# Repacking the pair products of a DLRM tower: one store as they lie, a tile packed by group, and other head steps

### Which function is being tuned?

```python
e = stack([tbl_f[ids[:, f]] for f in range(26)], axis=1)        # 2048 x 26 x 64
x = layer_norm(r_dense_t @ Wd.T, gd, bd)                        # 2048 x 128
y = layer_norm(einsum('bnd,ed->bne', e, Ws), gs, bs)
y = layer_norm(einsum('bne,pn->bep', y, Wsi), gsi, bsi)         # 2048 x 128 x 32
T = concatenate([x[:, None, :], swapaxes(y, 1, 2)], axis=1)     # 2048 x 33 x 128
Z = einsum('bnd,bmd->bnm', T, T)
z = layer_norm(Z[:, TRIL_I, TRIL_J] @ Wl.T, gl, bl)             # 528 pairs -> 512, of which 384 are kept
h = concatenate([z * (arange(512) < 384), r_dense_t], axis=1)
h = maximum(h @ W_top1 + b_top1, 0)                             # H1 = 512
h = maximum(h @ W_top2 + b_top2, 0)                             # H2 = 256
return h @ W_top3                                               # 2048 x 1
```

### What does the change do?

The pairs of a block are stored by one DMA, in the order in which they lie on their partitions, where four DMAs turned them. `packed` is laid out by group, `[P, 4, STEPS, UNIT]`, and filled by nine loads of four or five columns and two of single ones; the columns of step 4 have moved to step 0. The splitting into high and low parts turns the order back. The wide layer takes its high parts first and waits for the low parts later. Head steps come one slot earlier. For the last block, the dense part of H1 runs ahead of the wide layer, and eight matmuls into an unused place follow that layer. H2, its activation and the output wait half by half.

```diff
-STRIPS = [(1, 0, 4, 0, 0), (5, 4, 4, 0, 31), (9, 8, 4, 0, 58), (13, 12, 4, 0, 81), (17, 16, 4, 0, 100),
-          (21, 20, 4, 0, 115)]
-STRIPS += [(25, 24 + n, 1, LAST, 65 + 7 * n) for n in range(4)] + [(29, 28 + n, 1, LAST, 97 + 3 * n) for n in range(4)]
+STRIPS = [(1, 0, 4, 1, 0), (5, 4, 4, 1, 31), (29, 28, 4, 1, 58), (9, 8, 5, 0, 65), (24, 23, 5, 0, 88),
+          (14, 13, 5, 0, 97), (19, 18, 5, 0, 115)]
...
-CUTS = {31: (16, 15), 23: (15, 8), 19: (15, 4)}
+CUTS = {31: (16, 15), 23: (12, 11)}
...
-        packed = sb("packed", [P, STEPS, HALF])
+        packed = sb("packed", [P, 4, STEPS, UNIT])
...
+        def room(k):
+
+            flat = spill[k % 2].rearrange("q p n -> (q p n)")[0:P * ITEMS * UNIT]
+            return flat.rearrange("(j p q n) -> j p q n", j=4, p=PROJ, q=ITEMS)
+
+        def store_pairs(eng, k):
+            eng.dma_start(room(k).rearrange("j p q n -> (j p) q n"), pairs[k % 2]).then_inc(spilled, 16)
+
+        def load_pieces(eng, k):
+
+            for p0, n, q0, nq, step0, row0 in PIECES:
+                eng.dma_start(packed[row0:row0 + n, :, step0:step0 + nq, :].rearrange("p j s n -> p j (s n)"),
+                              room(k)[:, p0:p0 + n, 1 + q0:1 + q0 + nq, :].rearrange("j p q n -> p j (q n)")
+                              ).then_inc(repacked, 16)
+
+        def load_columns(eng, k):
+
+            for row0, q in COLUMNS:
+                eng.dma_start(packed[row0:row0 + PROJ, :, LAST, :],
+                              room(k)[:, :, q, :].rearrange("j p n -> p j n")).then_inc(repacked, 16)
...
-                room = spill[k % 2, :, :, 0:HALF]
-                for j in range(4):
-                    sp.dma_start(room[:, :, UNIT * j:UNIT * j + UNIT].rearrange("q p n -> p q n"),
-                                 pairs[k % 2][32 * j:32 * j + 32]).then_inc(spilled, 16)
-                sp.wait_ge(spilled, 64 * k + 64)
-                for p0, n, q0, nq, step0, row0 in PIECES:
-                    sp.dma_start(packed[row0:row0 + n, step0:step0 + nq, :],
-                                 room[1 + q0:1 + q0 + nq, p0:p0 + n].rearrange("q p n -> p q n")
-                                 ).then_inc(repacked, 16)
-                for p0, q0, n, row0 in CORNERS:
-                    sp.dma_start(packed[row0:row0 + 4 * n, LAST, :],
-                                 room[1 + q0:5 + q0, p0:p0 + n, :]).then_inc(repacked, 16)
-                for row0, q in ((0, 0), (PROJ, ITEMS - 1)):
-                    sp.dma_start(packed[row0:row0 + PROJ, LAST, :], room[q]).then_inc(repacked, 16)
+                store_pairs(sp, k)
+                sp.wait_ge(spilled, 16 * k + 16)
+                load_pieces(sp, k)
+                load_columns(sp, k)
...
             def o_mm(i, o, piece):
...
+                steps = range(STEPS)[pack_parts[piece]]
+                pe.wait_ge(packed_high, 4 * i + (2 * o + piece + 1))
+                for st in steps:
+                    nc.tensor.matmul(o_ps, packed_h[:, st, :], wl_h[:, st, :], start=(st == 0), stop=False)
+                    nc.tensor.matmul(o_ps, packed_h[:, st, :], wl_l[:, st, :], start=False, stop=False)
+                pe.wait_ge(packed_low, 4 * i + (2 * o + piece + 1))
+                for st in steps:
+                    ins = nc.tensor.matmul(o_ps, packed_l[:, st, :], wl_h[:, st, :], start=False,
+                                           stop=(st == STEPS - 1))
                 if piece == 1:
                     ins.then_inc(o_done, 1)
+                    if is_final(i, o):
+                        keep_warm()
+
+            def keep_warm():
+
+                for n in range(WARM):
+                    nc.tensor.matmul(y_ps[:, n % 2, :], wl_h[:, 0, 0:P], wl_h[:, 0, :], start=True, stop=True)
...
+            def h1_dense_final():
+
+                dense_wait(FINAL // 2, FINAL % 2)
+                for c in range(4):
+                    h1_part(FINAL % 2, c, range(D_CH), fresh=(c < 2))
...
-            head_early = {2: [(2, lambda i, o: h1_mm(i, o, 0))], 3: [(2, lambda i, o: h1_mm(i, o, 2))],
-                          0: [(3, lambda i, o: h1_mm(i, o, 3))], 1: [(3, h2_mm)]}
-            head_late = {3: [(1, lambda i, o: o_mm(i, o, 0))], 0: [(2, lambda i, o: o_mm(i, o, 1))], 1: [(2, z_turn)],
-                         2: [(2, lambda i, o: h1_mm(i, o, 1)), (3, yo_mm)]}
+            head_early = {1: [(2, lambda i, o: h1_mm(i, o, 0))], 2: [(2, lambda i, o: h1_mm(i, o, 2))],
+                          3: [(2, lambda i, o: h1_mm(i, o, 3))], 0: [(3, h2_mm)]}
+            head_late = {2: [(1, lambda i, o: o_mm(i, o, 0))], 3: [(1, lambda i, o: o_mm(i, o, 1))], 0: [(2, z_turn)],
+                         1: [(2, lambda i, o: h1_mm(i, o, 1)), (3, yo_mm)]}
...
             def h2_act(i, o):
-                act.wait_ge(h2_done, 2 * i + (o + 1))
                 for c in range(H2_CH):
-                    ins = nc.scalar.activation(h2_sb[:, c, :], h2_place(c), ACT.Relu, bias=b2_sb[:, c:c + 1])
-                ins.then_inc(h2_relu, 1)
+                    act.wait_ge(h2_done, 4 * i + (2 * o + c + 1))
+                    nc.scalar.activation(h2_sb[:, c, :], h2_place(c), ACT.Relu, bias=b2_sb[:, c:c + 1]).then_inc(h2_relu, 1)
```

More of the change, by code:

```diff
@@ L33 @@
 STEPS = 5
-LAST = STEPS - 1
-STRIPS = [(1, 0, 4, 0, 0), (5, 4, 4, 0, 31), (9, 8, 4, 0, 58), (13, 12, 4, 0, 81), (17, 16, 4, 0, 100),
-          (21, 20, 4, 0, 115)]
-STRIPS += [(25, 24 + n, 1, LAST, 65 + 7 * n) for n in range(4)] + [(29, 28 + n, 1, LAST, 97 + 3 * n) for n in range(4)]
+LAST = 0
+STRIPS = [(1, 0, 4, 1, 0), (5, 4, 4, 1, 31), (29, 28, 4, 1, 58), (9, 8, 5, 0, 65), (24, 23, 5, 0, 88),
+          (14, 13, 5, 0, 97), (19, 18, 5, 0, 115)]
 ROW_SUM, ROW_ONE = 64, 96
@@ L53 @@
     done = 0
-    if step0 == LAST:
-        continue
     for n in CUTS.get(PROJ - p0, (PROJ - p0,)):
@@ L58 @@
         done += n
-CORNERS = [(25, 24, 7, 65), (29, 28, 3, 97)]
-PACK_DMAS = len(PIECES) + len(CORNERS) + 2
+COLUMNS = [(0, 0), (PROJ, ITEMS - 1)]
+PACK_DMAS = len(PIECES) + len(COLUMNS)
 HALF = BODY // 2
 BLK_SLOTS = HALF // UNIT
-O_FIRST = 9
+FINAL = BLOCKS - 1
+WARM = 8
 def tile_first(t):
@@ L303, in build_program, with is_final @@
         x_slots = {0: 1, 3: 2, 6: 3}
-        halves = [slice(0, STEPS // 2), slice(STEPS // 2, STEPS)]
+        halves = [slice(3, STEPS), slice(0, 3)]
         def prepares(i):
             return isinstance(i, int) and i < 2
+        def is_final(i, o):
+            return isinstance(i, int) and 2 * i + o == FINAL
         def h1_place(c):
@@ L332, in head_slots, with head_rest @@
                     step(i, o)
-        def head_rest(early, late):
+        def head_rest(early, late, before_final):
             first = PASSES * SLOTS
-            for group in (range(BLOCKS - 1), range(BLOCKS - 1, BLOCKS)):
+            for group in (range(FINAL), range(FINAL, BLOCKS)):
+                if FINAL in group:
+                    before_final()
                 for t in range(first, first + 3 * BLK_SLOTS):
@@ L343, in head_rest, with by_step, with_groups @@
                                 step(k // 2, k % 2)
+        def room(k):
[12 more added lines that the diff above has]
+                              room(k)[:, :, q, :].rearrange("j p n -> p j n")).then_inc(repacked, 16)
+        def by_step(t, steps):
+            return t[:, :, steps, :].rearrange("p j s n -> p s j n")
+        def with_groups(t, steps):
+            return t[:, steps, :].rearrange("p s (j n) -> p s j n", j=4)
+        pack_parts = (slice(0, 3), slice(3, STEPS))
         @block.sync
@@ L510, in o_mm @@
                 if piece == 0:
-                    pe.wait_ge(packed_low, 4 * i + 2 * o + 2)
                     wait(pe, zn_done, 2 * i + o)
[L513 to L519, removed]
+                    wait(pe, yo_copied, FINAL if is_final(i, o) else 2 * i + (o - 1))
+                steps = range(STEPS)[pack_parts[piece]]
[7 more added lines that the diff above has]
+                                           stop=(st == STEPS - 1))
                 if piece == 1:
                     ins.then_inc(o_done, 1)
+                    if is_final(i, o):
[3 more added lines that the diff above has]
+                    nc.tensor.matmul(y_ps[:, n % 2, :], wl_h[:, 0, 0:P], wl_h[:, 0, :], start=True, stop=True)
             def z_turn(i, o):
@@ L527, in z_turn, with h1_part @@
                 ins.then_inc(z_turned, 1)
+            def h1_part(o, c, parts, fresh=True):
+                for n in parts:
+                    m = (n + Z_CH) % (Z_CH + D_CH)
+                    x = z_sb[:, m, :] if m < Z_CH else dense_sb[o % 2][:, m - Z_CH, :]
+                    ins = nc.tensor.matmul(h1_place(c), w1_sb[:, m, c * P:(c + 1) * P], x,
+                                           start=(n == 0 and fresh), stop=(n == Z_CH + D_CH - 1), skip_group_check=True)
+                return ins
@@ L529, in h1_mm, with dense_wait @@
+            def dense_wait(i, o):
+                wait(pe, h2_relu, 4 * i + 2 * o)
```

(73 more changed lines are left out.)

### What does the profiler show before the change?

The page is one execution under the profiler, slowest core; times in us unless marked ns, Lnnn a source line. Parts: engine busy times, 40 slices in busy tenths (PEclk is TensorE's granted clock), DMA queues, the critical chain, the costliest instruction groups (busy, mean ns, idle before and its releaser), DMA issues.

```text
span 591.8 us, 18223 instructions
## 1 busy us (share of the span) xinstructions
PE 518.1 (88%) x7507; PEld 401.8 (68%) x7507; DVE 357.5 (60%) x583; ACT 299.0 (51%) x704; POOL 403.8 (68%) x420
## 2 busy tenths in 40 slices
PE   1669898989897999799779999899997989899986
PEld 0545576677676777687657777687775776677765
DVE  6666658776664666666437676666664666567400
ACT  1245655555553555545436565546554555556422
POOL 5777777777777777777777777777777777771000
PEclk9998979999998999999879999989998999899998
DMA  7521341424242322415142333315142423213210
GB/s 222 169 63 28 76 81 26 81 40 85 41 80 42 66 58 42 82 27 95 30 75 51 53 71 53 71 28 96 27 88 37 75 47 66 59 30 74 39 32 2
DMA packets 118183, 37.18 MB, mean 63 GB/s; under 512 B 99153, under 2 KB 110033, under 8 KB 117841
## 3 DMA queue, kind: packets, MB, share of 16 engines
q1 hardware_dynamic: 104498, 22.30, 18.3%
q0 software_dynamic: 13312, 13.66, 12.7%
q10 hardware_dynamic: 288, 0.01, 0.0%
HBM read 27.01 MB, written 8.92 MB: 61 GB/s over the span
## 4 chain that ended last, share of the span: by engine, by line
POOL 48%; PE 25%; issue 17%; DVE 5%; ACT 2%; DMA 2%; ACTq 0%; DVEq 0%
POOL rows L424 48%; PE head_ps L541 5%; PE u_ps L476 5%; PE head_ps L519 3%; PE front_ps L452 2%; PE y_ps L493 2%; PE head_ps L549 2%; DMA rows<-in_table,idx_all 2%; PE z_ps L504 2%; PE front_ps L444 1%; PE head_ps L571 1%; PE y_ps L490 1%; DVE rows_n L876 1%; DVE prod L864 1%; DVE items L890 1%
## 5 line engine op out<-in xcount | busy, mean ns | idle before, releaser
L424 POOL DMA_INDIRECT rows<-in_table,idx_all x416 | 403.6, 970 | 131.6 <-issue 125.3
L883 DVE TENSOR_REDUCE y_sum<-y_sq 128x32 f32<-128x1024 f32 x64 | 78.0, 1219 | 83.4 <-ACT y_sq L700 83.4
L476 PE MATMUL u_ps<-pat,rows_n 128*64 128x192 f32 (+4 forms) x1024 | 87.6, 317 | 6.1 <-DVE rows_n L876 6.0
L476 PEld LDWEIGHTS u_ps<-pat,rows_n 128*64 128x64 f32 x1024 | 74.0, 145 | 18.5 <-issue 9.8
L444 PEld LDWEIGHTS front_ps<-eye_sb,rows 128*128 128x128 f32 x208 | 22.8, 147 | 87.6 <-DMA rows<-in_table,idx_all 59.6
L890 DVE TENSOR_TENSOR items<-y_ps,y_inv 128x1024 f32<-128x1024 f32 x64 | 78.4, 1224 | 2.2
L683 ACT ACTIVATE row_std<-row_var,eps_sb 128x8 f32<-128x8 f32 (+1 forms) x64 | 19.2, 300 | 114.8 <-DVE row_var L867 107.2
L700 ACT ACTIVATE y_sq<-y_ps 128x1024 f32<-128x1024 f32 x64 | 65.6, 1024 | 16.8 <-PE y_ps L493 16.3
L444 PE MATMUL front_ps<-eye_sb,rows 128*128 128x128 f32 x208 | 38.7, 301 | 37.0 <-DMA rows<-in_table,idx_all 36.9
L493 PE MATMUL y_ps<-u_sb,ws_g 64*128 64x512 f32 x256 | 67.5, 602 | 0.0
L504 PEld LDWEIGHTS z_ps<-items 128*32 128x32 f32 x4096 | 47.8, 110 | 19.6 <-issue 12.5
(11 more groups left out here) (120 smaller groups left out, 677.0 us busy)
## 6 DMA issues: line engine op xcount, KB each, us to landing
spill<-pair_mem SPq DMA_DIRECT2D x64, 136.0 KB
rows<-in_table,idx_all POOLq DMA_INDIRECT x416
dense_mem<-in_dense SPq DMA_DIRECT2D x4, 512.0 KB, 4.7
dense_sb<-in_dense SPq DMA_DIRECT2D x32, 64.0 KB
packed<-spill SPq DMA_DIRECT2D x64, 30.0 KB
head_mem<-in_wl SPq DMA_DIRECT2D x1, 1280.0 KB
w_sb<-in_w SPq DMA_DIRECT2D x1, 1280.0 KB, 6.5
packed<-spill SPq DMA_DIRECT2D x16, 54.0 KB
```

The source lines that it names most:

```text
L424: pool.indirect_dma_start(rows[h][:, t, :], None, table, bass.IndirectOffsetOnAxis(ap=idx_all[:, at:at + 1], axis=0)).then_inc(gathered[h] ...
L476: ins = nc.tensor.matmul(u_ps[64 * x:64 * x + 64, (lo - b0) * PROJ:(hi - b0) * PROJ], rows_n[:, ch * CHUNK_TILES + t, :], pat[:, t, lo - t ...
L883: V.tensor_reduce(out=y_sum[:], in_=y_sq[:], axis=AX, op=ALU.add).then_inc(y_summed, 1)
```

### How long did it take before?

| | |
|---|---|
| time | 593.11 us (591.32 to 593.69) |
| profiled execution: time, span | 593.64 us, 591.8 us |
| mean granted TensorE clock | 0.963 |
| PE, matmul | 518.1 us busy, 88% |
| POOL, gathers | 403.8 us, 68% |
| DVE | 357.5 us, 60% |
| ACT | 299.0 us, 51% |
| chain that ended last | POOL 48%, PE 25%, issue 17%, DVE 5% |
| DMA packets | 118183, of which 99153 are under 512 B |

### What did the forecast say?

Gathers were taken to bound most of the kernel, about 530 us. In the tail, a final wide layer starting 2.0 us earlier (2.9 less 0.9), H1 2.0 and halves 0.7 summed to -4.7: 588.2 us, range 584.5 to 591.

### Faster or slower?

Run time went down by 1.4%.

| | before | after |
|---|---|---|
| time, median | 592.46 us (591.32 to 593.69, 4 runs) | 584.29 us (582.50 to 585.54, 4 runs) |
| ratio to before | | 0.9858 (95% interval 0.9835 to 0.9882) |
| profiled execution: time, span | 593.64 us, 591.8 us | 584.21 us, 582.4 us |
| last gather starts | 534.73 us | 533.10 us |
| DMA packets | 118183 | 51750 |

The change made the kernel 8.2 us faster.

The account below looks back on a forecast made before the run.

Parts of the forecast that it names:

- head steps one slot earlier: In the tail, the head of the block before the last loses one H1 chunk and six wide-layer matmuls: 2.9 us less.
- dense part ahead of the wide layer, high parts first: In the final block, 16 x 0.144 = 2.3 us of dense matmuls come first; 0.9 us was to reach the path.
- H1 of the final block without its dense part: In the final block, H1 shrinks from 40 instructions to 24: 2.3 us less 0.3 already overlapped, so 2.0 us gained.
- H2 and the output by halves: At the end of the tail, H2 and the output by halves were estimated to gain 0.7 us.
- The passes are bound by the gathers: Most of the kernel: 416 gathers at 970 ns, 0.3 us between, need about 530 us; no gain counted from larger packets.
- The transfers end earlier but are partly hidden: In the tail, one store (0.8) and eleven loads (4.7) end near 565.7 us instead of 568.9, partly hidden behind ScalarE.
- The warming matmuls fill an idle stretch: In the final block, the warming matmuls only fill an idle stretch; no gain or cost was given.
- The rival, head steps that wait for loads in each block: Earlier head steps wait for unlanded loads, half a microsecond of TensorE lost in 16 blocks: 596 us; slower had chance 0.06.

### Why the prediction fell short

The main cause: the last block reaches its wide layer 3.3 us sooner behind its pairs, 12.27 us instead of 15.60, because two waits that ended nearly together were shortened at once. One is the head of the block before, behind whose output ScalarE splits the last block; the other is the transfers of the pairs, with the dense features behind them. With both put back and everything else as changed, the wide layer started 15.53 us after the pairs and the kernel took 588.53 us; with the new transfers alone 14.51 and 588.16, with the earlier head steps alone 16.74 and 589.80, with both 12.27 and 584.29. In the times neither brings a gain that stands out by itself. Together they bring 3.2 of the 7.0 us of the tail in the traces (a tail of 30.12 us with both put back), 4.2 us by the medians, and 5.8 us by the ratios to the kernel before, which was timed beside each of them. The other 3.8 us of the tail, or 3.1 us by the medians (591.61 to 588.53, timed beside each other), come with the rearranged final block, the halves, the warming matmuls and a difference in clock.

The forecast of the tail by its own terms, and what the traces show for each, in us:

| term | forecast | measured |
|---|---|---|
| head steps one slot earlier | 2.9 | 2.2 |
| dense part ahead of the wide layer, high parts first | -0.9 | -0.05 |
| H1 of the final block without its dense part | 2.0 | 1.3 |
| H2 and the output by halves | 0.7 | 2.25 |
| TensorE's clock behind the wide layer | not counted | 1.2 |
| sum, with rounding | 4.7 | 7.0 |

Each is a difference between single traces. From the wide layer to H2 the changed kernel and three of its variants (old head steps, both put back, dense features ahead of the old store) took 9.66 us each, so these stretches repeat well while the clock is the same.

- **The passes are bound by the gathers, and I counted nothing for them: right.** 416 gathers took 967 ns each after, 970 before, and GpSimd's idle time between two gathers was 0.30 us in either, not a wait for another engine. The DMA engines' busy share between 90 and 500 us fell from 0.32 to 0.26, and the gathers did not gain by it. The last gather started 1.63 us earlier in the trace after, but that is scatter: with the old stores it started at 534.73, 532.12, 535.94 and 533.66 us, with the single store at 533.10, 534.29, 535.35 and 532.45.
- **The transfers end earlier but are partly hidden: right, and the sizes too.** The last load was to be issued 565.7 - 557.9 = 7.8 us after the pairs instead of 11.0; it was 7.1. The store gave most: from its issue to the first load 2.94 us instead of 5.41, for the same 544 KB in runs of 4352 B instead of 128 B. While the stores ran, the DMA engines were about fully busy in both kernels, but moved 166 GB/s before (share 1.01, 560 to 562 us) and 395 after (0.96, 556.3 to 557.7). The Trainium skill, on its page "DMA: Bandwidth & Descriptors", section Specifications, asks for at least 512 B per transfer for the full rate, and the two traces agree with their 2.94 against 5.41. The change also has one issue instead of four and another order in DRAM, so the runs do not price the packet size alone.
- **A step that failed: "H2 and the output by halves give an estimated 0.7".** This was mis-sized, and it is the largest error of the sum: 2.25 us. The halves were counted for the final block alone, but the block before it runs the same steps in the tail, ahead of the split. With transfers and head steps put back, its H2 started 0.67 us after the last piece of H1 instead of 1.29, and its output came 2.88 us after the start of H2 instead of 3.41: 1.13 us, and by just that the split came sooner (12.99 us after the pairs instead of 14.12). In the final block it was 0.62 us ahead of H2 and 0.50 behind it.
- **A step that failed: the row of H1, 5.77 us for 40 matmuls, was taken for full speed.** In that execution of the kernel before, TensorE went into H1 at a granted clock of 0.57. From the transposition to the fourth part of H1 it took 579.24 to 583.50, 4.26 us, where the changed kernel with the dense part in its old place took 575.50 to 578.52, 3.02, at 1.00. The sum has no term for these 1.2 us. They are one execution's: whether other executions of the kernel before lose them was not traced, so this part of the agreement between traces and times may be chance.
- **A step that failed: "16 x 0.144 = 2.3 us, of which I let 0.9 reach the path".** From the split to the wide layer it was 1.53 us, where it had been 1.48. Two effects cancel: with the dense part back behind the wide layer, that layer started 0.65 us after the split, so the dense part ahead costs 0.88, and taking the high parts first gives back 0.83. Most of the 2.05 us of the dense part ran while ScalarE and VectorE split the block, a time that TensorE had idled through before.
- **The head of the block before leaves the tail sooner by 2.9 us: smaller, but covered by the halves.** With the old steps and the new transfers the split came 2.24 us later than after, so the earlier steps are 2.2 of the 3.38 us between the last pairs and the split; the rest is the 1.13 of the halves.
- **H1 of the final block shorter by 2.0 us: too much.** From the wide layer to H2 it was 3.18 us shorter, but only 1.27 of it is the dense part (10.93 us with the dense part in its old place, 9.66 after). The others are the clock, 1.24, and H2's wait for ScalarE, 0.62, gone with the halves. As the wide layer starts 0.88 us earlier without the dense part ahead of it, moving it gained 0.39 us.
- **The warming matmuls fill an idle stretch: not settled.** Without them the profiled execution kept a clock of 1.00 and had the same tail (26.92 against 26.88 us), but the median of the timed runs was 586.07 us (583.38 to 587.65).
- **The rival, head steps that wait for loads in each block: did not happen.** TensorE's waits between 90 and 540 us were as before, 26.0 us for gathered rows where it had been 28.3, and none for packed parts.

That the total came within 0.2 us of the range owes something to luck: the terms for the head steps and for H1 were too large by 1.4 us together, and hid part of the 3.6 us that the other three lacked. The remaining 1.2 us between the 8.2 us of the medians and the 7.0 us of the traces' tails lie within the scatter of the gathers' end.

### What carries over to other kernels?

In a tail, draw every chain that ends in the first shared step, here the transfers, the head of the block before on ScalarE, and the dense load behind the transfers, and shorten them together: in the traces one alone moved the wide layer by 1.0 us (the transfers) or not forward at all (the head steps), both together by 3.3. Ask of each edit how often it runs in the tail: the halves worked in the last two blocks, not in one. Work that is put ahead of a wait costs only what the engine would not have idled anyway, so charge it against the idle time in the row. And read the granted clock of the rows that a sum rests on: a stretch at half clock in one execution is not a price.

### What was not expected of the hardware?

- The gathers kept their pace while the DMA packets of the kernel fell from 118183 to 51750: a median gather took 945 or 944 ns, with 0.30 us between two. The start of the last gather still moved by up to 3.8 us from one execution to the next (532.12 to 535.94), as some gathers took longer, up to 3.0 us; the sum of all 416 was 401.0 us in the first of these and 404.8 in the second.
- The clock after a short idle stretch was not the same each time. Behind the final wide layer TensorE had 0.86 us of matmuls in 2.8 us in the kernel before, and went on at 0.57; in the changed kernel without its warming matmuls it had 0.73 us in 3.2 and went on at 1.00. Where it had waited 3.06 us for dense features it went on at 0.55, and 16 matmuls took 3.50 us instead of 2.05.
